# One norm moved from GpSimd to VectorE, first steps spread over other engines, and all instruction lists reordered

### What is the reference?

```python
x = x + L0_xattn(layernorm(x), ctx)   # 16 heads of 8; causal mask
x = x + L0_ffn(layernorm(x))          # ternary weights, rows rounded to 8 bits
x = x + L1_xattn(layernorm(x), ctx)   # as L0, no mask
x = x + L1_ffn(layernorm(x))          # 128 -> 512 -> 128, gelu, plus products of rows 1 to 16
...
# L0_ffn:
scale = 1.0 / clip(mean(abs(w)), 1e-05);  wq = clip(round(w * scale), -1, 1) / scale
scale = 127.0 / clip(max(abs(x), -1), 1e-05);  xq = clip(round(x * scale), -128, 127) / scale
out = bitlinear(silu(bitlinear(x, w_gate)) * bitlinear(x, w_up), w_down)
```

### Which lines change?

The norm ahead of the feed-forward block of layer 0 moves from GpSimd to VectorE, as a scalar-tensor-tensor instruction whose second factor is broadcast; the norm of layer 1 takes the same form where it was. In the fill, ScalarE takes over the centering matrix and the identities (from GpSimd), the scaled query bias and the sums of the absolute weights (from VectorE). GpSimd takes over the spread of one group of keys, the spread of the value bias and the clipping of the weights (from VectorE). The ones-rows of the second batch's keys travel with the keys instead of in a transfer of their own. The first transfer of keys holds one batch instead of two. TensorE gets two more stretches of warm-up products, and all lists have a new order.

```diff
-            pool.tensor_scalar(cen[:, :], i32[:, :], 1.0 / D, None, ALU.subtract).then_inc(s_cen, 1)
+            act.activation(cen[:, :], i32[:, :], ACT.Identity, bias=ncen[:, :], scale=1.0).then_inc(s_cen, 1)
...
-            pool.tensor_copy(i16[:, :], i32[:, :]).then_inc(s_id, 1)
-            pool.tensor_copy(ibf[:, :], i32[:, :]).then_inc(s_id, 1)
+            act.copy(i16[:, :], i32[:, :]).then_inc(s_id, 1)
+            act.copy(ibf[:, :], i32[:, :]).then_inc(s_id, 1)
...
-            dve.tensor_scalar(bqs[:, ly * D:(ly + 1) * D], (bq0[:, :], bias[:, BI_Q:BI_Q + D])[ly], SCALE, None,
-                              ALU.mult).then_inc(s_bqs, 1)
+            act.activation(bqs[:, ly * D:(ly + 1) * D], (bq0[:, :], bias[:, BI_Q:BI_Q + D])[ly], ACT.Copy,
+                           scale=SCALE).then_inc(s_bqs, 1)
...
-            dve.tensor_reduce(wsum[:, :], wf0[:, :, :], AX.X, ALU.add,
-                              apply_absolute_value=True).then_inc(s_ws, 1)
+            for w in range(3):
+                act.activation(wtmp[:, w, :], wf0[:, w, :], ACT.Abs, accum_out=wsum[:, w:w + 1]).then_inc(s_ws, 1)
...
-            dve.tensor_scalar(wtmp2[:, :, :], wtmp[:, :, :], ROUND, 1.0, ALU.subtract, ALU.min).then_inc(s_wc, 1)
-            dve.wait_ge(s_wc, 1)
-            dve.tensor_scalar(wq[:, :, :], wtmp2[:, :, :], -1.0, None, ALU.max).then_inc(s_wq, 1)
+            pool.tensor_scalar(wtmp2[:, :, :], wtmp[:, :, :], ROUND, 1.0, ALU.subtract, ALU.min).then_inc(s_wc, 1)
+            pool.wait_ge(s_wc, 1)
+            pool.tensor_scalar(wq[:, :, :], wtmp2[:, :, :], -1.0, None, ALU.max).then_inc(s_wq, 1)
...
-            pool.tensor_scalar(xr[:, b % 2, :], x[:, b, :], fmv[:, b % 2, 0:1], frs[:, b % 2:b % 2 + 1],
-                               ALU.subtract, ALU.mult).then_inc(s_xr, 1)
+            dve.scalar_tensor_tensor(out=xr[:, b % 2, :], in0=x[:, b, :], scalar=fmv[:, b % 2, 0:1],
+                                     in1=frs[:, b % 2:b % 2 + 1].to_broadcast([128, D]), op0=ALU.subtract,
+                                     op1=ALU.mult).then_inc(s_xr, 1)
...
-            dve.tensor_scalar(xn[:, b % 2, :], x[:, b, :], mv[:, b % 2, 0:1],
-                              rs[:, (L * B + b) % RS:(L * B + b) % RS + 1], ALU.subtract, ALU.mult).then_inc(s_xn, 1)
+            dve.scalar_tensor_tensor(out=xn[:, b % 2, :], in0=x[:, b, :], scalar=mv[:, b % 2, 0:1],
+                                     in1=rs[:, (L * B + b) % RS:(L * B + b) % RS + 1].to_broadcast([128, D]),
+                                     op0=ALU.subtract, op1=ALU.mult).then_inc(s_xn, 1)
...
-                sp.dma_start(kbd[i:3 * R:PER, i, :, b, :], kf[i:3 * R:PER, b, :, :]).then_inc(d_kf[b], 16)
+                sp.dma_start(kbd[i:KP:PER, i, :, b, :], kf[i:KP:PER, b, :, :]).then_inc(d_kf[b], 16)
...
             hi_k1(1)
-            scale_weights()
+            exp(1, 0)
             copy_ov(0)
+            exp(1, 1)
+            exp(1, 2)
             copy_qsa(3)
-            exp(1, 0)
-            exp(1, 1)
-            copy_ot(0)
-            exp(1, 2)
             exp(1, 3)
             copy_v(4)
+            copy_ot(0)
+            scale_weights()
+            copy_ov(1)
             copy_qsa(4)
...
             rstd_ffn(0)
-            norm_ffn(0)
-            add_bias(3)
-            add_bias(4)
-            zero_pairs()
+            clip_weights()
+            x_round(0)
+            x_scales(0)
             cut(2, 0)
```

More of the change, by code:

```diff
@@ L545, in part_odd @@
                                    hsel[:, :].unsqueeze(2).to_broadcast([3 * NP, 2, D]), ALU.mult).then_inc(s_od, 1)
-            zero_kbd(0)
-            center()
             zero_vx()
             rstd(0)
-            identities()
             rstd(1)
+            spread_kp(2)
+            spread_kp(3)
+            zero_kbd(0)
+            spread_bv()
+            rstd(2)
             hi_q(1)
             split_q(1)
-            spread_kp(3)
-            rstd(2)
+            rstd(3)
             zero_kbd(1)
-            rstd(3)
+            hi_q(2)
+            hi_q(3)
+            split_q(2)
+            split_q(3)
             rstd(4)
[L561 to L569, removed]
             rstd(5)
             rstd(6)
-            split_q(4)
+            cut(0, 0)
+            zero_pairs()
+            hi_q(4)
+            cut(0, 1)
+            cut(0, 2)
+            cut(0, 3)
             cut(1, 0)
@@ L611, in _ @@
-            h_scale(0)
-            cut(4, 0)
             x_round(2)
             x_scales(2)
+            cut(4, 0)
+            hi_q(7)
             cut(4, 1)
             cut(4, 2)
-            add_bias(6)
+            cut(4, 3)
             x_up(2)
-            hi_q(7)
-            cut(4, 3)
-            rstd(8)
[L622 to L626, removed]
+            h_scale(1)
+            rstd_ffn(3)
+            add_bias(4)
@@ L627, in _ @@
+            hidden(2)
+            split_q(7)
+            rstd(8)
+            x_scales(3)
+            x_round(3)
             cut(5, 0)
             cut(5, 1)
-            x_round(3)
             hi_q(8)
-            x_scales(3)
             cut(5, 2)
+            cut(5, 3)
             split_q(8)
-            cut(5, 3)
+            x_up(3)
+            rstd_ffn(4)
             h_scale(2)
-            rstd_ffn(4)
-            x_up(3)
-            norm_ffn(4)
+            hidden(3)
+            add_bias(5)
@@ L639, in _ @@
+            x_scales(4)
+            add_bias(6)
+            x_up(4)
+            x_round(4)
             rstd(9)
[L640 to L643, removed]
             cut(6, 0)
-            rstd(10)
             cut(6, 1)
-            hi_q(9)
             cut(6, 2)
@@ L650, in _ @@
             h_scale(3)
-            split_q(9)
+            hi_q(9)
             hidden(4)
             rstd_ffn(5)
-            norm_ffn(5)
+            rstd(10)
+            split_q(9)
             cut(7, 0)
+            cut(7, 1)
+            h_scale(4)
             x_round(5)
-            h_scale(4)
             x_scales(5)
-            cut(7, 1)
+            add_bias(7)
             cut(7, 2)
@@ L662, in _ @@
             x_up(5)
+            hi_q(10)
+            rstd_ffn(6)
+            hidden(5)
             rstd(11)
[L664 to L667, removed]
             split_q(10)
-            add_bias(7)
+            x_round(6)
             x_scales(6)
-            x_round(6)
+            x_up(6)
+            h_scale(5)
+            rstd(12)
+            rstd_ffn(7)
+            hi_q(11)
+            split_q(11)
+            hidden(6)
+            x_round(7)
+            x_scales(7)
+            x_up(7)
+            hi_q(12)
+            split_q(12)
             add_bias(8)
+            hidden(7)
+            h_scale(6)
             add_bias(9)
[L674 to L685, removed]
             add_bias(10)
             add_bias(11)
-            split_q(12)
-            hidden(7)
-            h_scale(6)
+            add_bias(12)
+            add_bias(13)
             rstd(13)
-            h_scale(7)
             hi_q(13)
-            add_bias(12)
             split_q(13)
             rstd(14)
+            h_scale(7)
             hi_q(14)
+            rstd(15)
             split_q(14)
-            rstd(15)
             rstd1(0)
-            add_bias(13)
+            rstd1(1)
             hi_xn(0)
@@ L715, in _ @@
             hi_xn(2)
-            add_bias1(3)
[L717 to L724, removed]
+            hi_xn(3)
+            part_odd(1)
+            rstd1(4)
+            part_odd(2)
+            part_odd(3)
+            hi_xn(4)
+            rstd1(5)
+            rstd1(6)
+            hi_xn(5)
+            add_bias1(3)
+            rstd1(7)
+            add_bias1(4)
             part_odd(4)
-            rstd1(6)
-            rstd1(7)
             hi_xn(6)
+            add_bias1(5)
+            add_bias1(6)
+            add_bias1(7)
             part_odd(5)
@@ L937, in _ @@
             hi_kf(0, 3)
+            identities()
+            scale_bq(0)
+            spread_ka(1)
             hi_kf(1, 0)
             hi_kf(1, 1)
+            copy_qsa(0)
+            load_ffn0()
             hi_kf(1, 2)
             hi_kf(1, 3)
-            spread_ka(1)
-            copy_qsa(0)
+            send_kf(1, 2, 4)
+            hi_k(0, 0)
+            load_bias()
+            copy_qsa(1)
             copy_v(0)
-            hi_k(0, 0)
-            send_kf(1, 2, 4)
+            hi_k(0, 1)
@@ L947, in _ @@
+            weight_means()
             copy_v(1)
-            copy_qsa(1)
-            hi_k(0, 1)
+            shift_first()
+            send_k0(0, 1, 0, 4)
+            exp(0, 0)
             copy_v(2)
-            shift_first()
+            copy_qsa(2)
+            hi_k1(0)
             copy_v(3)
-            hi_k1(0)
-            exp(0, 0)
+            scale_bq(1)
             exp(0, 1)
+            exp(0, 2)
+            exp(0, 3)
             center_copy(1)
-            exp(0, 2)
-            copy_qsa(2)
@@ L1425, in _ @@
             lo_kf(0, 3)
```

(324 more changed lines are left out.)

461 lines of the change are left out of this document (225 added, 236 removed).

### What did one profiled run look like?

The page is one execution under the profiler, slowest core; times in us unless marked ns, Lnnn a source line. Parts: engine busy times, 40 slices in busy tenths (PEclk is TensorE's granted clock), DMA queues, the critical chain, the costliest instruction groups (busy, mean ns, idle before and its releaser), DMA issues.

```text
span 144.9 us, 4607 instructions
## 1 busy us (share of the span) xinstructions
PE 131.8 (91%) x1425; PEld 90.7 (63%) x1425; DVE 123.3 (85%) x375; ACT 101.2 (70%) x233; POOL 103.6 (72%) x209
## 2 busy tenths in 40 slices
PE   5859999999699999899998997999999998997993
PEld 1535566677255575666564764467777776886982
DVE  5699899996659899889989988999999899879751
ACT  4425585976437988888988897888778784846260
POOL 8852947599979999999979988943645478367100
PEclk9999999999869999999999999999999999999999
DMA  4994111001000000005000000000000000000031
GB/s 112 371 404 69 43 39 34 14 13 33 28 1 5 5 21 23 24 4 151 20 21 20 6 21 18 18 17 14 14 3 1 11 4 9 4 4 6 21 94 37
DMA packets 7343, 6.37 MB, mean 44 GB/s; under 512 B 3928, under 2 KB 6424, under 8 KB 7320
## 3 DMA queue, kind: packets, MB, share of 16 engines
q1 hardware_dynamic: 5984, 3.89, 9.5%
q10 hardware_dynamic: 1336, 2.19, 4.6%
HBM read 4.01 MB, written 0.52 MB: 31 GB/s over the span
## 4 chain that ended last, share of the span: by engine, by line
PE 47%; POOL 20%; DVE 13%; issue 12%; ACT 4%; DMA 3%; SPq 0%; POOLq 0%; DVEq 0%
PE psO L1905 6%; PE psB L1985 6%; PE psB L1888 5%; PE psX L1994 5%; POOL pt L517 5%; PE psA L1868 4%; POOL frs L433 3%; PE psX L1925 3%; DMA x<-x_in 3%; POOL xb L496 2%; POOL hid L480 2%; POOL xr L470 2%; DVE mxn L1263 2%; PE psK L1730 2%; PE psO L1758 2%
## 5 line engine op out<-in xcount | busy, mean ns | idle before, releaser
L1263 DVE TENSOR_REDUCE mxn<-psA 128x4 f16<-128x480 f32 x64 | 39.6, 651 | 1.0 <-PE psA L1868 0.9
L855 ACT ACTIVATE pt<-psB 120x512 f32<-120x512 f32 x64 | 36.1, 601 | 4.2 <-PE psB L1888 3.3
L1888 PE MATMUL psB<-qs,kbd 100*120 100x128 f16 x256 | 23.5, 223 | 0.0
L1868 PE MATMUL psA<-kbd,qs 100*128 100x480 f16 x64 | 22.9, 369 | 0.6 <-ACT upc L890 0.3
L1888 PEld LDWEIGHTS psB<-qs,kbd 100*120 100x120 f16 x256 | 19.5, 133 | 2.6 <-DMA qs<-sht 0.3
L1905 PE MATMUL psO<-pt,vx 120*18 120x128 f32 x512 | 20.6, 281 | 0.5 <-POOL pt L517 0.2
L517 POOL TENSOR_SCALAR_AFFINE_SELECT pt<-pt 120x444 f32<-120x444 f32 x32 | 19.0, 612 | 0.7 <-ACT pt L855 0.6
L1905 PEld LDWEIGHTS psO<-pt,vx 120*18 120x18 f32 x512 | 11.6, 99 | 7.5 <-issue 2.9
L426 POOL TENSOR_TENSOR rs<-ve,mhalf 128x1 f32<-128x1 f32 x24 | 13.3, 558 | 3.7 <-DVE ve L1169 3.7
L415 POOL CAST qx<-qf 128x256 f16<-128x256 f32 x15 | 5.9, 397 | 10.3 <-DVE qf L1254 10.3
L914 ACT ACTIVATE ht<-psB,b1c 128x128 f32<-128x128 f32 x32 | 9.1, 374 | 5.9 <-PE psB L1985 5.3
(11 more groups left out here) (160 smaller groups left out, 333.7 us busy)
## 6 DMA issues: line engine op xcount, KB each, us to landing
wf<-w_ffn ACTq DMA_DIRECT2D x1, 768.0 KB, 8.1
kbd<-kh SPq DMA_DIRECT2D x32, 15.0 KB
wf<-w_ffn SPq DMA_DIRECT2D x1, 512.0 KB, 3.9
ev<-xhl SPq DMA_DIRECT2D x32, 1.5 KB
out<-x SPq DMA_DIRECT2D x8, 64.0 KB, 1.6
qi<-q_in ACTq DMA_DIRECT2D x1, 384.0 KB, 10.4
x<-x_in SPq DMA_DIRECT2D x1, 384.0 KB, 9.2
ki<-k_in SPq DMA_DIRECT2D x1, 360.0 KB, 5.9
```

The source lines that it names most:

```text
L855: act.activation(pt[:, u % PR, :], psB[0:KK, u % 2, :], ACT.Exp).then_inc(s_exp, 1)
L1263: dve.tensor_reduce(mxn[:, j % 2, g:H:G], psA[:, u % 2, 0:PER * KK].rearrange("p (i k) -> p i k", i=PER), AX.X, ALU.max, negate=True).then ...
L1868: pe.matmul(psA[:, u % 2, 0:PER * KK], qs[0:KP, j % QS, g, :], kbd[:, :, g, b, :], start=ly == 1, stop=True).then_inc(s_a, 1)
L1888: mm = pe.matmul(psB[0:KK, u % 2, i * 128:(i + 1) * 128], kbd[:, i, g, b, :], qs[0:KP, j % QS, g, :], start=ly == 1, stop=True, skip_group ...
```

### What were the times without the change?

| | before |
|---|---|
| time, median of 3 runs | 145.93 us (145.1 to 146.82) |
| time of the profiled execution | 146.81 us |
| its span in the trace | 144.9 us |
| instructions | 4607 |
| TensorE matmul busy | 131.8 us (91%) |
| TensorE weight loads busy | 90.7 us (63%) |
| VectorE busy | 123.3 us (85%) |
| GpSimd busy | 103.6 us (72%) |
| ScalarE busy | 101.2 us (70%) |
| chain of waits, shares of the span | PE 47%, POOL 20%, DVE 13%, issue 12%, ACT 4%, DMA 3% |

### What did the forecast say?

No engine alone was taken to bound it: waits pass from VectorE to GpSimd to TensorE. Gains of about 1.4, 1 and 1 us, 3.4 us, less some 0.4 us for the clipping, gave 3.0 us: 142.9 us, range 139.8 to 146.6.

### Did it help?

Change in run time: +7.0%.

The changed kernel takes 156.16 us (median of 4 runs, 154.45 to 156.61) against 145.51 us before. The ratio is 1.070 with a 95% interval of 1.059 to 1.081: it is 7% slower. The profiled execution took 154.45 us and has a span of 152.6 us, 7.7 us more than the trace of the kernel before. It is the fastest of the four runs, and the profiled run of the kernel before was its slowest, so the traces show less of the difference than the medians (10.7 us).

A forecast was written before the change was run, and what follows sets the result against it.

The forecast's parts named there:

- the 3.4 us that I had added up from the other steps: Whole kernel: 1.4 us from the fill, 1 us from later weight scaling, about 1 us from four shorter norms.
- the price of the clipping: Clipping on GpSimd, before 60 us: two passes of 1536 cost about 4.2 us, charged as some 0.4 us of the time.
- the other side: Clipping holds up masks and first feed-forward block 4.2 us, added norms delay row maxima: about 148.5 us; over 1% slower 0.16.
- The norm at 0.34 us, eight times: Feed-forward norm: 0.34 us each on VectorE against 0.80 on GpSimd; between 60 and 90 us about 1 us gained.
- 1.4 us from the query bias: In the fill: scaling the first query bias moves from VectorE to ScalarE, taking 1.40 us off the chain.
- the chain is on VectorE for most of the fill: In the fill: the chain of waits was read as lying on VectorE for most of it; no size given.
- The weight scaling put later: 1 us: ScalarE's weight scaling, 2.10 us of chain at 26 us, placed behind exponentials it delayed: half gained, 1 us.
- Behind 90 us nothing: From 90 us on: no gain, since the chain is almost wholly on TensorE and its work stays.

### Why was the prediction wrong?

**The main cause.** The change made the kernel 7% slower because it put the clipping of the weights on GpSimd. There the two instructions take 5.42 and 4.09 us; on VectorE they took 1.00 and 1.22 us. They run without a break from 35.6 to 45.2 us, in front of the masks and of the first rounding of the feed-forward block, and from 40 to 45 us TensorE works for 0.33 us. Two runs show it from both sides: with this move alone the kernel before took 156.3 us instead of 145.5 (the whole change: 156.2), and with the clipping alone back on VectorE the changed kernel took 148.6 us. That is still 3.1 us above the kernel before, so the 3.4 us that I had added up from the other steps did not come either.

**The step that failed: the price of the clipping.** I sized it at 4.2 us from GpSimd's masking step (612 ns for 444 elements, 1.4 ns each), and then charged 0.4 us of it to the end, as if GpSimd's queue could take it up. It measured 9.5 us (3.5 and 2.7 ns for each of 1536 elements), 7.3 us more than on VectorE, and all of that reached the end: putting the clipping back shortened the changed kernel by 7.5 us, and moving it alone lengthened the kernel before by 10.8 us. Two things in the profile before argued against both halves. The norm itself was a two-step instruction of the same kind on GpSimd and took 0.80 us for 128 elements, 6 ns each with its fixed part; that was the row to size by, and twice 12 times it, as a bound, would have given 19 us. And GpSimd was busy for 28.65 of 30 us in that stretch, so no slack was there. The time that I gave for the other side, 148.5 us, named the mechanism (masks and the first block held up by the clipping), but with the same wrong size.

**The norm at 0.34 us, eight times.** The size was off and so was the worth. On VectorE the same-sized instruction took 738 ns on average in the changed kernel, 531 ns once the clipping was gone from GpSimd, and 3.33 us beside the clipping. Its least time, 342 ns, is the one that I had taken from a row of another form. Moved alone in the kernel before it made the time 1.1% longer (147.5 against 145.7 us). Under the new lists it does pay: putting it back on GpSimd there cost 3.4 us (152.0 against 148.6 us). So the move and the order of the lists belong together, and a sum by steps could not show that.

The Trainium skill, page "SBUF — State Buffer", section "Who interferes with whom", says that a VectorE instruction with two inputs in SBUF contends with a GpSimd instruction that reads SBUF, and not with one that only writes it. The trace agrees for the norm, whose new form has two such inputs (0.35 us where no GpSimd instruction ran beside it, 3.33 us beside the clipping). In the fill a subtraction with two inputs in SBUF took 0.96 us beside spreads of the keys on GpSimd and 0.29 us without them. The product behind it, with two such inputs too, took 0.84 us although by the records only a zeroing of the keys ran beside it, which only writes, and 0.65 us without: there the trace does not agree. The section calls the shared ports an exclusive lock; here the norm ended at 39.88 us and GpSimd's record of the first step at 41.05 us, so by the records the norm was through 1.2 us before that step.

**The fill: 1.4 us from the query bias.** The bias left the chain as predicted (1.40 us on VectorE became 0.31 us on ScalarE, beside the chain). But the reading that the chain is on VectorE for most of the fill was wrong: of its first 24.4 us in the kernel before, 5.9 us are VectorE's and 12.5 us TensorE's. And the first exponential came 3.0 us later, at 24.1 us. GpSimd's two spreads of the keys and the zeroing behind them now ran beside VectorE's first steps, and three of these took 0.70, 0.96 and 0.84 us; with GpSimd's work moved away they took 0.29, 0.29 and 0.65 us. Those 1.3 us did not bring the first exponential forward (24.9 us in that trace), nor did putting back part of the transfers that ScalarE issues in the fill (23.7 us). ScalarE's sums of the weights, which now run from 19.2 to 21.1 us ahead of it, were not tested. Where the 3.0 us come from stays open.

**The weight scaling put later: 1 us.** In the changed kernel it cannot be seen behind the clipping. With the clipping on VectorE the first gate came 0.7 us before that of the kernel before, although the first exponential came 2.0 us later. From the first exponential to the first gate the kernel before took 21.2 us, and the four kernels with the new lists and the clipping on VectorE (alone, or with transfers, the norm or GpSimd's work of the fill moved as well) 18.1 to 19.9 us, the one with the norm back on GpSimd among them (18.1 us). So behind the fill the new lists did bring 1.3 to 3.1 us in that stretch; how much of it is the weight scaling, no run separates.

**Behind 90 us nothing.** This term failed as well: I had put it at nothing because TensorE's work stays, and the work stayed, but TensorE no longer set the pace. With the clipping on VectorE the last gate starts 1.6 us ahead of the kernel before (90.2 against 91.8 us), and the lead is lost again behind it: from the last gate to the end it is 53.0 to 53.5 us in the three traces with the old lists (the kernel before, and with the clipping or the norm alone moved) and 55.5 to 56.0 us in the five with the new ones. From 90 to 125 us TensorE is busy for 34.25 us in the kernel before, and for 31.9 to 32.0 us in the four kernels with the new lists and the clipping on VectorE. From 90 us to the end the chain of waits spends 0.3 us on VectorE in the kernel before, and 9.0 to 12.1 us in those four. Part of it lies at the very end: from the last norm of layer 1 on it is 14.4 to 14.5 us with the old lists and 15.4 to 15.8 us with the new ones. One step of that stands in the lists in order of time (the kernel before first, then the changed one): the last norm, in its new form and now beside an addition on GpSimd, takes 1.12 us instead of 0.34.

```profile
130.41 0.34 DVE L1412 TENSOR_SCALAR xn<-x,mv,rs 128x128 f32<-128x128 f32 x1
...
136.54 1.27 POOL L489 TENSOR_TENSOR xb<-x,bias 128x128 f32<-128x128 f32 x3
136.88 1.12 DVE L1411 SCALAR_TENSOR_TENSOR xn<-x,mv,rs 128x128 f32<-128x128 f32 x1
```

So the traces put most of the 1 to 2% that stay with the clipping on VectorE behind the last gate. No run puts back the order there, or that norm's form, alone, so the share of each is open.

### What carries over to other kernels?

Size an instruction that changes engine by a row of the same operation on the target engine, and of several lengths if there are any: a masking step at 1.4 ns an element says nothing of a two-step arithmetic instruction at 3.5. On an engine with an in-order list that is as full as GpSimd was here (28.65 of 30 us), a long instruction can cost its whole length when the next ones in its list feed the chain; ask first what stands behind it. And an instruction's time on VectorE has to be read together with what GpSimd runs at that moment: the same norm took from 0.34 to 3.33 us. Nor is a stretch safe because the work of its fullest engine stays, if its lists are reordered: TensorE was busy for 34.25 of 35 us there before, and for 32.0 us with the new lists and the clipping on VectorE.

### What did the runs show of the hardware that was not expected?

GpSimd took 5.42 us for a subtraction and a minimum on 128x1536 values of 32 bits, and 4.09 us for a maximum with 16-bit output; VectorE took 0.95 and 0.96 us for the same when no GpSimd instruction ran beside it, a factor of 5.7 and 4.3. The Trainium skill, page "GPSIMD Engine Reference", section "4.1 Engine selection", advises VectorE for element-wise work and calls GpSimd roughly line-rate for one input; the advice holds here, the rate does not, and the measurement decides.

TensorE's granted clock followed the standstill. Between 30 and 60 us it was 0.94 in the kernel before, 0.89 in the changed one, 0.83 with the clipping alone moved, and 1.00 with the clipping on VectorE. In the changed kernel TensorE had run 0.33 us in the 5 us up to 45 us, and behind that the same four products took twice as long as later, at 1.2 instead of 2.4 GHz. The chain of waits of after, the second line from 11 us later:

```profile
46.46 0.06 PE psB L1887
46.52 0.47 PE psB L1891 x4
...
57.59 0.24 PE psB L1891 x4
```

This comes on top of the standstill itself.
